# Zero products and quarter loads in the prologue, shorter Pool steps, key stacks in lots and in padded rows

**Trace summary.** One profiled execution on the slowest core, in us unless ns is written; L12 is line 12 of the kernel. 1 busy time (PEld: TensorE's weight loads), 2 busy tenths in 40 slices (PEclk: granted clock), 3 DMA queues, 4 the chain that ended last, 5 costly groups with the idle time before them and its releaser, 6 DMA issues.

```text
span 545.3 us, 9577 instructions; the slowest of 8 cores (533.4 to 545.3 us)
## 1 busy us (share of the span) xinstructions
PE 485.8 (89%) x3776; PEld 421.9 (77%) x3776; DVE 283.0 (52%) x666; ACT 216.1 (40%) x567; POOL 63.1 (12%) x49
## 2 busy tenths in 40 slices
PE   2989999979999997888899968988999999998596
PEld 2978777669999876666899866767999998776343
DVE  2747776267343468764712567744612223687322
ACT  3510474332122247872323146654111221586220
POOL 0310000032000048302400000003400000000000
PEclk9969999999999998998799977999999999999779
DMA  6640200693479960000249999200445999951720
GB/s 168 196 136 1 98 1 2 242 339 119 161 233 116 147 251 1 1 2 2 77 159 148 114 264 382 100 1 1 154 155 189 197 118 318 323 233 22 288 78 16
DMA packets 18184, 75.70 MB, mean 139 GB/s; under 512 B 3892, under 2 KB 11297, under 8 KB 12892
## 3 DMA queue, kind: packets, MB, share of 16 engines
q1 hardware_dynamic: 18140, 75.08, 50.5%
HBM read 66.00 MB, written 0.20 MB: 121 GB/s over the span
## 4 chain that ended last, share of the span: by engine, by line
PE 74%; DVE 8%; ACT 7%; DMA 6%; issue 3%; SPq 2%; DVEq 0%
PE ring L582 37%; PE wide L885 15%; PE ring L597 9%; DMA keys<-weights 5%; PE wide L720 4%; PE wide L739 2%; PE wide L746 2%; ACT weights L1104 2%; PE ring L687 2%; SPq L494 2%; PE ring L979 1%; DMA first_matrices<-in_wk 1%; DVE negmax L1379 1%; DVE queries_or_hidden L1387 1%; ACT scores_kept L1089 1%
## 5 line engine op out<-in xcount | busy, mean ns | idle before, releaser
L597 PE MATMUL ring<-ident,weights 100*121 100x100 f32 x384 | 67.5, 293 | 13.1 <-ACT weights L1104 11.6
L597 PEld LDWEIGHTS ring<-ident,weights 100*121 100x121 f32 x384 | 54.4, 196 | 22.5 <-ACT weights L1104 18.1
L582 PE MATMUL ring<-xnT,first_matrices 128*128 128x200 f32 x352 | 67.3, 353 | 1.5 <-ACT xnT L1051 0.9
L582 PEld LDWEIGHTS ring<-xnT,first_matrices 128*128 128x128 f32 x352 | 65.0, 204 | 2.2 <-ACT xnT L1051 1.4
L1379 DVE TENSOR_REDUCE negmax<-ring 100x1 f32<-100x361 f32 x96 | 49.5, 525 | 13.9 <-PE ring L582 13.6
L582 PE MATMUL ring<-xnT,expert_slots 128*128 128x200 f32 x320 | 56.1, 332 | 0.0
L1387 DVE COPY queries_or_hidden<-ring 121x300 f32<-121x300 f32 x104 | 47.6, 463 | 13.4 <-PE ring L597 12.8
L582 PEld LDWEIGHTS ring<-xnT,expert_slots 128*128 128x128 f32 x320 | 54.4, 190 | 0.0
L1674 DVE TENSOR_TENSOR queries_or_hidden<-query_parts_or_active,scores_kept 128x400 f32<-128x400 f32 x32 | 25.2, 793 | 52.9 <-ACT query_parts_or_active L1200 52.9
L1104 ACT ACTIVATE weights<-scores_kept,negmax 100x361 f32<-100x361 f32 x64 | 38.0, 594 | 28.9 <-DVE negmax L1376 28.9
L885 PE MATMUL wide<-queries_or_hidden,first_matrices 128*128 128x200 f32 x256 | 48.1, 346 | 0.9 <-DVE queries_or_hidden L1674 0.9
(11 more groups left out here) (230 smaller groups left out, 775.4 us busy)
## 6 DMA issues: line engine op xcount, KB each, us to landing
first_matrices<-in_experts SPq DMA_DIRECT2D x6, 2048.0 KB, 26.8
expert_slots<-in_experts SPq DMA_DIRECT2D x6, 2048.0 KB, 21.1
keys<-weights SPq DMA_DIRECT2D x48, 180.5 KB, 16.3
first_matrices<-in_experts SPq DMA_DIRECT2D x4, 1536.0 KB, 7.0
expert_slots<-in_experts SPq DMA_DIRECT2D x4, 1536.0 KB, 9.9
first_matrices<-in_experts SPq DMA_DIRECT2D x5, 1024.0 KB, 5.1
expert_slots<-in_experts SPq DMA_DIRECT2D x4, 1024.0 KB, 13.3
matrices<-in_matrices SPq DMA_DIRECT2D x3, 1280.0 KB, 16.8
```

The lines of the kernel that those rows point to most:

```text
L582: op = pe.matmul(o, l, r, start=first, stop=last)
L597: op = pe.transpose(o, i, ident[0:rows, 0:rows])
```

**Starting point.**

| what | value |
|---|---|
| time, median of 3 runs | 543.95 us (540.49 to 559.81) |
| profiled execution, its own time | 547.16 us |
| span of the profile (slowest core, core 3) | 545.3 us (cores 533.4 to 545.3) |
| granted clock of the cores, mean | 0.946 to 0.965 |
| busy: PE / DVE / ACT / POOL | 485.8 / 283.0 / 216.1 / 63.1 us |
| chain that ended last, by engine | PE 74%, DVE 8%, ACT 7%, DMA 6% |
| in that chain, key stacking DMAs | 4.7% landing, 1.7% issuing |
| key stacking DMAs: count, size, median to landing | 48, 180.5 KB, 16.3 us |
| longest Pool step of the key rotation | 3.44 us (205.24 us from the start) |

**Task.**

```python
x = x + tanh(g_xattn[L]) * xattn_L(layernorm(x), ctx)   # L = 0..3
x = x + tanh(g_ffn[L])   * ffn_L(layernorm(x))          # 8 experts each
# xattn_0: 16 heads of 64, masks; k = ctx @ Wkv[:, :1024], v = ctx @ Wkv[:, 1024:]
# xattn_1..3: 16 heads of 16
#   2: q and k are rotated (rope) and rms-normed
#   scores = q @ k.T / 4 (abs in layer 1), softmax, @ v, @ Wo
```

**Modification.**

- TensorE multiplies a tile of zeros 17 times (128x128 by 128x512, bf16) before its first product of keys.
- Wk arrives and is split in quarters of 256 columns; quarters 0 and 1 come ahead of the context of batch 1.
- Pool's split of Wv waits until the normed x of both batch rows is written.
- The rotation of the keys runs on one tile of 256 columns a step, where it ran on three or six; the last two additions still run over all.
- The stack of layer 2 is issued in a quarter, a quarter and a half, behind the loads that follow experts 1, 2 and 3; the other two still behind expert 3.
- Key parts and stacks have rows of 736 bf16 elements (1472 bytes) where they had 722 (1444 bytes), with zeros behind; the whole row is copied, and a gap of 8 columns is put before the parts.

```diff
-BUSY_PHASE, BUSY_FIRST, BUSY_HEAD = 20, 16, 2
+BUSY_PHASE, BUSY_FIRST, BUSY_HEAD, BUSY_LOADING = 20, 16, 2, 17
+ROW = 736
-    keys = sb("keys", [128, 8 * NB * CE])
-    M.kstack = keys[0:16 * STACK, 0:8 * NB * C].bitcast(BF16)...
+    keys = sb("keys", [128, HEADS * ROW // 2])
+    M.kstack = keys[0:16 * STACK, :].bitcast(BF16)...
-    weights = sb("weights", [128, PARTS * KD * NB * C // 2])
+    sb("gap_before_rows", [128, 8])
+    weights = sb("weights", [128, PARTS * KD * ROW // 2])
...
-    def stack_keys():
-        for s in range(STACK):
+    def stack_keys(part, parts):
+        for s in range(part * STACK // parts, (part + 1) * STACK // parts):
...
-    for n in range(2):
-        load(f"ctx_{n}", M.ctxT[:, :, n, :], A["ctxT"][:, :, n, :])
-        load(f"wk_{n}", M.w0["wk"][:, :, n * 512:(n + 1) * 512], A["wk0"][n])
+    for b in range(NB):
+        load(f"ctx_{b}", M.ctxT[:, :, b, :], A["ctxT"][:, :, b, :])
+        for n in (2 * b, 2 * b + 1):
+            load(f"wk_{n}", M.w0["wk"][:, :, n * 256:(n + 1) * 256], A["wk0"][n])
...
+            if L == 1 and e in (1, 2):
+                sp.wait_ge(M.k_parts.sem, M.k_parts.at(str(L + 1)))
+                stack_keys(e - 1, 4)
             if e == 3:
                 sp.wait_ge(M.k_parts.sem, M.k_parts.at(str(L + 1)))
-                stack_keys()
+                for part in (0, 1) if L != 1 else (1,):
+                    stack_keys(part, 2)
...
+    pe.wait_ge(M.still_set, 1)
+    for _ in range(BUSY_LOADING):
+        pe.matmul(M.wide[:, 1, :], M.still[:, 0:128], M.still[:, :], start=True, stop=True)
     for half in range(2):
         for b in range(NB):
             pe.wait_ge(M.ctx_split["low"].sem, M.ctx_split["low"].at(b))
-            pe.wait_ge(M.wk_split["low"].sem, M.wk_split["low"].at(half))
             for m in range(4 * half, 4 * half + 4):
+                pe.wait_ge(M.wk_split["low"].sem, M.wk_split["low"].at(m // 2))
...
-        for b in range(NB):
-            t = slice(b * KT, (b + 1) * KT)
-            pool.tensor_tensor(M.rot_c[:, t, :], M.rot[:, t, :], M.cos, ALU.mult)
+        for t in tiles:
+            pool.tensor_tensor(M.rot_c[:, t, :], M.rot[:, t, :], M.cos[:, t % KT, :], ALU.mult)
...
-        pool.tensor_tensor(M.rot, M.rot_c, M.rot_s, ALU.add).then_inc(M.k_rotated.sem, M.k_rotated.one("sum"))
+        for t in tiles:
+            op = pool.tensor_tensor(M.rot[:, t, :], M.rot_c[:, t, :], M.rot_s[:, t, :], ALU.add)
...
+    pool.wait_ge(M.xn_ready.sem, M.xn_ready.at(("a0", NB - 1)))
     for n in range(2):
         pool.wait_ge(M.loaded[f"wv_{n}"], 16)
```

More of the change, by code:

```diff
@@ L263, in place @@
     M.kT0 = parts_over("keys_high", 8 * NB * CE)[:, :].rearrange("p (m t) -> p m t", m=8)
-    keys = sb("keys", [128, 8 * NB * CE])
-    M.kstack = keys[0:16 * STACK, 0:8 * NB * C].bitcast(BF16).rearrange("p (h t) -> p h t", h=HEADS)
+    keys = sb("keys", [128, HEADS * ROW // 2])
+    M.kstack = keys[0:16 * STACK, :].bitcast(BF16).rearrange("p (h t) -> p h t", h=HEADS)
     turned = SLOTS3_WIDTH + NB * QUADS * S
@@ L308, in place @@
     M.ident16 = sb("ident16", [128, 128], BF16)
+    M.still = sb("still", [128, 512], BF16)
     M.negmax = sb("negmax", [S, HEADS_ALL])
@@ L366, in place @@
     M.logs_ready = steps("logs_ready", norms[:5] + ["keys"] + norms[5:9] + ["queries0", "queries1"] + norms[9:])
-    M.ctx_split, M.wk_split = [{n: steps(f"{what}_{n}", range(2)) for n in ("high", "low")} for what in ("ctx", "wk")]
+    M.ctx_split, M.wk_split = [{n: steps(f"{what}_{n}", range(parts)) for n in ("high", "low")} for what, parts in (("ctx", 2), ("wk", 4))]
+    M.still_set = sem("still_set")
     M.wv_split = steps("wv_split", range(2))
@@ L406, in place @@
     M.small_loaded = {n: sem(f"{n}_loaded") for n in M.small}
-    M.loaded = {n: sem(f"{n}_loaded") for n in ("ctx_0", "ctx_1", "x", "wk_0", "wk_1", "wq", "wv_0", "wv_1", "wo", "cos",
+    M.loaded = {n: sem(f"{n}_loaded") for n in ("ctx_0", "ctx_1", "x", "wk_0", "wk_1", "wk_2", "wk_3", "wq", "wv_0", "wv_1", "wo", "cos",
                                                 "sin", "matrices_1", "matrices_2", "matrices_3")}
@@ L1276, in high_keys @@
                 first_high(name, M.kT0[:, m, b * CE:(b + 1) * CE], bank(M, name)[:, 0:CE])
[L1278 to L1285, removed]
+    for b in range(NB):
+        act.wait_ge(M.loaded[f"ctx_{b}"], 16)
+        act.activation(M.ctx_high[:, :, b, :], M.ctxT[:, :, b, :], ACT.Copy)\
+            .then_inc(M.ctx_split["high"].sem, M.ctx_split["high"].one(b))
+        for n in (2 * b, 2 * b + 1):
+            act.wait_ge(M.loaded[f"wk_{n}"], 16)
+            cols = slice(n * 256, (n + 1) * 256)
+            act.activation(M.w_high["wk"][:, :, cols], M.w0["wk"][:, :, cols], ACT.Copy)\
+                .then_inc(M.wk_split["high"].sem, M.wk_split["high"].one(n))
     high_keys(0)
@@ L1748, in vector_program @@
     dve.memset(M.eps[:, 1:2], 16 * RMS_EPS).then_inc(M.eps_set, 1)
+    dve.memset(M.still[:, :], 0.0).then_inc(M.still_set, 1)
     def low_keys(half):
@@ L1757, in low_keys @@
                     .then_inc(done.sem, done.one(name))
[L1760 to L1767, removed]
+    for b in range(NB):
+        dve.wait_ge(M.ctx_split["high"].sem, M.ctx_split["high"].at(b))
+        dve.tensor_tensor(M.ctx_low[:, :, b, :], M.ctxT[:, :, b, :], M.ctx_high[:, :, b, :].bitcast(F32), ALU.subtract)\
+            .then_inc(M.ctx_split["low"].sem, M.ctx_split["low"].one(b))
+        for n in (2 * b, 2 * b + 1):
+            dve.wait_ge(M.wk_split["high"].sem, M.wk_split["high"].at(n))
+            cols = slice(n * 256, (n + 1) * 256)
+            dve.tensor_tensor(M.w_low["wk"][:, :, cols], M.w0["wk"][:, :, cols], M.w_high["wk"][:, :, cols].bitcast(F32), ALU.subtract)\
+                .then_inc(M.wk_split["low"].sem, M.wk_split["low"].one(n))
     low_keys(0)
@@ L1837, in split_keys @@
             pool.wait_ge(M.hidden_ready.sem, M.hidden_ready.at((2, 0, 3)))
[L1838 to L1841, removed]
+        high, middle, low = [M.kparts[:, n, :, 0:NB * C] for n in range(PARTS)]
+        pool.memset(M.kparts[:, :, :, NB * C:], 0.0)
+        then(pool.tensor_copy(high, M.kT))
+        then(pool.tensor_tensor(M.kT, M.kT, high, ALU.subtract))
+        then(pool.tensor_copy(middle, M.kT))
+        pool.tensor_tensor(low, M.kT, middle, ALU.subtract)\
             .then_inc(M.k_parts.sem, M.k_parts.one(str(L)))
@@ L1848, in rotate_keys, with half @@
         pool.wait_ge(M.loaded["sin"], 16)
-        for b in range(NB):
-            t = slice(b * KT, (b + 1) * KT)
-            pool.tensor_tensor(M.rot_c[:, t, :], M.rot[:, t, :], M.cos, ALU.mult)
-            def half(buf, n):
-                return buf.rearrange("p t (m a w) -> p (t m) a w", m=KD, a=2)[:, :, n, :]
+        tiles = range(NB * KT)
+        def half(buf, n):
+            return buf.rearrange("p (m a w) -> p m a w", m=KD, a=2)[:, :, n, :]
+        for t in tiles:
+            pool.tensor_tensor(M.rot_c[:, t, :], M.rot[:, t, :], M.cos[:, t % KT, :], ALU.mult)
@@ L1856, in rotate_keys @@
             for n in range(2):
-                op = pool.tensor_tensor(half(M.rot_s[:, t, :], n), half(M.rot[:, t, :], 1 - n),
-                                        half(M.sin, n), ALU.mult)
+                op = pool.tensor_tensor(half(M.rot_s[:, t, :], n), half(M.rot[:, t, :], 1 - n), half(M.sin[:, t % KT, :], n), ALU.mult)
         then(op)
-        pool.tensor_tensor(M.rot, M.rot_c, M.rot_s, ALU.add).then_inc(M.k_rotated.sem, M.k_rotated.one("sum"))
+        for t in tiles:
+            op = pool.tensor_tensor(M.rot[:, t, :], M.rot_c[:, t, :], M.rot_s[:, t, :], ALU.add)
@@ L1861, in rotate_keys @@
+        op.then_inc(M.k_rotated.sem, M.k_rotated.one("sum"))
         pool.wait_ge(M.k_rotated.sem, M.k_rotated.at("sum"))
[L1862 to L1867, removed]
+        for t in tiles:
+            op = pool.tensor_tensor(M.squares[:, t, :], M.rot[:, t, :], M.rot[:, t, :], ALU.mult)
@@ new lines, in rotate_keys, with dims @@
+        then(op)
+        def dims(t):
+            return M.squares[:, t, :].rearrange("p (m d h) -> p m d h", m=KD, d=16)
+        for w in (8, 4):
+            for t in tiles:
+                op = pool.tensor_tensor(dims(t)[:, :, 0:w, :], dims(t)[:, :, 0:w, :], dims(t)[:, :, w:2 * w, :], ALU.add)
+            then(op)
+        every = M.squares.rearrange("p t (m d h) -> p (t m) d h", m=KD, d=16)
+        then(pool.tensor_tensor(every[:, :, 0:2, :], every[:, :, 0:2, :], every[:, :, 2:4, :], ALU.add))
@@ L1868, in rotate_keys @@
+        pool.tensor_tensor(M.inv_k[:, :, :].rearrange("p t (m h) -> p (t m) h", m=KD), every[:, :, 0, :], every[:, :, 1, :],
                            ALU.add).then_inc(M.k_summed, 1)
@@ L1945, in laid_out @@
     halves = lambda w: tiles(w).reshape(128, KD, 2, 512).transpose(2, 0, 1, 3)
-    A["wk0"] = halves(g["L0_xattn_Wkv"][:, :1024])
+    A["wk0"] = tiles(g["L0_xattn_Wkv"][:, :1024]).reshape(128, KD, 4, 256).transpose(2, 0, 1, 3)
```

**Estimate beforehand.** The prediction took TensorE to bound the kernel nearly everywhere (74% of the chain of waits). From 543.95 us it took 9 for the prologue, 0.6 for stacking and 2 for short Pool steps: about 532 us, 525 to 539 in 8 of 10 cases.

**After the run.** Slower: a run takes 0.89% more time than it did.

The change makes the kernel slower: the ratio of its time to that of the kernel before is 1.0089, 95% interval 1.0063 to 1.0114, which is some 5 us more. The medians of all 20 runs each are 549.68 us and 543.54 us. 532 us was forecast, 525 to 539; the outcome lies outside that range and on the other side of the old time.

The account below looks back on a forecast made before the run.

Parts of the forecast that it names:

- "Minus 0.6" for the stacking: Key stack of layer 2: issuing it earlier saves the 0.60 us TensorE waited for it, though its chain share is 4.7%.
- "Minus 9" for the prologue: Before the queries of layer 0: earlier first product, Pool held back and warm TensorE start the queries 9 us earlier.
- late weights for queries or values and a second fall of the clock: Prologue rival: Wq and Wv land no earlier, TensorE waits, its clock falls; some 541 us, no change (within 2%: 0.48).
- "Up to 2.2" from a lower clock behind the start of the queries: Prologue: at full clock, the 6.50 us behind the start of the queries give back up to 2.2 us.
- "Minus 2" for the short Pool steps: Attention of layer 1: short Pool steps free VectorE, which a 3.44 us step can hold up; an estimated 2 us saved.
- Padded rows: no effect,: Key parts and stacks: padded rows speed DMAs that nothing else waits for, so no time was counted.

**Why the prediction was wrong.**

The forecast was 532 us, faster by 2%; the kernel became 0.9% slower. The main cause is the early issue of the key stack of layer 2 in lots. Two quarters of it, four DMAs of 184 KB each, now stand ahead of the loads of experts 6 and 7 in SyncE's queue, and the rest of the stack right behind them. The stacking keeps the DMA engines fully busy (share 1.1) at only 108 to 119 GB/s, so these 1 MB loads land 19.3 us after their issue, against 7.3 us before. TensorE waits 6.7 to 11.8 us for them, and after each wait it works at a lower clock for a while (16 products take 4.37 and 4.95 us instead of 2.87). With the stack in one piece again and all else changed, the kernel is 1.3% faster than before (ratio 0.987, 0.977 to 0.997); with the lots alone on the old kernel it is 2.3% slower (1.0228, 1.0117 to 1.034).

By the Trainium skill, DMA: Bandwidth & Descriptors, "Queues, rings and completion order", each DMA engine takes the descriptors of a queue in ring order, but a later one may finish its write before an earlier one. This trace agrees with both: the loads behind the stack land late, and a stacking DMA issued behind the load of expert 6 landed before it (283.4 against 286.9 us). By the Trainium skill, SBUF — State Buffer, "Door 1: The DMA port swizzle", a DMA that touches partitions 0 to 15 reaches 4 of 16 ports and was measured at 104 GB/s with 1 MiB. Each stacking DMA writes 16 partitions, and the 108 to 119 GB/s of this trace agree with it; no run here changed the number of partitions, so that they set the rate is not shown.

Point by point:

- **"Minus 0.6" for the stacking: the step that failed.** That TensorE waited only 0.60 us for the stack was right, and it was so on the slowest core alone; no other core waited for it. But I counted only what the stack's own wait could give back. I did not ask what the eight DMAs would now stand ahead of. The term measures +12.0 us (from the second products of the mixture to the next scores, 58.4 to 70.4 us), not -0.6. The price was in the old trace: the stretch in which the stack moved had a DMA share of 1.1 at 115 GB/s, and TensorE ran on because every expert load that it needed then was ahead of it, the last one with 3.0 us to spare (core 0). With one quarter issued early instead of two, TensorE waited 0 to 3.7 us.
- **"Minus 9" for the prologue: mis-sized.** The first product was forecast for 7.6 us and came at 8.11. The start of the queries was forecast for 25 to 26 us and came by 26.8 us on seven of eight cores (median 25.6). But the 9 us were counted from the slowest core's 34.50 us; the median core stood at 30.1 before. So 4.5 us are gained on the median core, of which 3.6 us are left at the scores of layer 1, and from slowest core to slowest core it is 4.9 us (34.50 to 29.57). Which of the parts of the prologue (products of zeros, quarters, Pool held back) earned what was not run apart. The stall behind Pool, too, was a matter of when Wv landed: at 15 us on core 0, whose norm of x was not held up, at 21.8 us on core 3, where it was. I had seen the forecast fail by late weights for queries or values and a second fall of the clock. TensorE did not wait for those weights on any core. What came late was the masks, and on the slow cores only: where the step on the mask starts at 21.3 us instead of 17, TensorE stands for 2.89 us, its clock falls (0.62 from 30 to 35 us), and the queries begin at 29.57 us.
- **"Up to 2.2" from a lower clock behind the start of the queries: hardly there.** The 92 products behind the start of the queries took 21.83 us on the slowest core before, 21.73 on core 4, and 19.58 to 19.68 on the other six, which had nothing to win. After, they take 21.58 us on the slowest core, which once more stood for 2.89 us, and 19.50 on core 1.
- **"Minus 2" for the short Pool steps: right in kind, a little small.** The attention of layer 1 up to the mixture's second products shrinks from 63.0 to 60.1 us on the median core; with the long steps put back it is 62.6. Two VectorE instructions that took 1.60 and 2.20 us beside the long steps take 0.59 and 0.93 us.
- **Padded rows: no effect,** as forecast, though not for the reason given: they do not speed the stacking DMAs either (16.3 and 16.8 us to landing, 113 to 121 GB/s before, 108 to 119 after). With the old rows put back the kernel took 1.0121 (1.0045 to 1.0196) of before, the same as the whole change.

The terms as measured on the median core, -3.6, -2.9 and +12.0 us, come to +5.5. The scores of layer 2 themselves begin 6.8 us later (314.1 to 320.9 us, medians of the cores, which do not add up exactly), and the time of the kernel is some 5 us longer.

**What to carry to other kernels.**

Before a transfer is issued earlier, list the loads that are in the queue with it, ahead and behind, and give it a price there: its bytes over its own rate, which may be far below that of a load (here 115 against 210 GB/s), less what those loads have to spare before they are needed (here 7.2 and 3.0 us). A share of the chain of waits says nothing about a gain when TensorE's own wait at that place is 0.6 us. And take a gain from several cores: the slowest core of one profile may owe its place to a chance of its loads, and the other cores soon become the limit.

**What the runs showed of the hardware.**

- A copy from SBUF to SBUF whose destination is 16 partitions moves 108 to 121 GB/s at a DMA share of 1.05 to 1.11, in rows of 1444 and of 1472 bytes alike. A load of 1 MB landed 4.7 us after its issue with no such copies near it, after 8.3 us with 16 of them right behind it, and after 19 us (median of two loads) with copies ahead and behind.
- With four such copies issued early TensorE waited 0 to 3.7 us for these loads, with eight 6.7 to 11.8 us: the cost is not linear, and the loads had 7.2 and 3.0 us to spare.
- After a wait of 4.08 us 16 products took 4.37 us, and after one of 5.41 us 4.95 us, where they take 2.87 us at full clock.
- A Pool step of 3.45 us stretched a VectorE step beside it from 0.59 to 1.60 us.
- The cores of a chip do not get their first megabytes at one rate: 121 GB/s on one and 248 GB/s on another in the same 5 us. On the cores that were late the queries began 4 to 6 us after the earliest.
